# The second pass's two 4096x4096 layers as seven block products instead of eight

## What was changed

In the second pass each of the two layers is cut into 2x2 blocks: 2048 inputs by 2048 outputs for the weights, 2048 hidden units by 512 rows for the hidden values. One group makes 128 outputs of the upper and 128 of the lower half, for both halves of the rows, out of seven products of 16 matmuls; before, it took eight times 16. The operand sums of the hidden values are made once per layer (`asum`, five buffers), those of the weights in each group (five of 128x2048, into `wt[0]` and `wt[1]` in turn), both by VectorE. ScalarE copies two products out of PSUM, VectorE combines the products in six steps, ScalarE takes the Gelu of the four results. The second pass's weights are loaded by DMAs of GpSimd that convert from f32 to bf16 straight into six tiles `wt`, without staging or a cast by VectorE; this holds for the gate stage and the last layer too, which are computed as before. The first pass stays as it was.

```diff
+        asum = [at(f"asum{i}", 81920 + 16384 * i, 8192, BF16) for i in range(5)]
+        h11, h22 = at("h11", 65536, 8192, BF16), at("h22", 163840, 8192, BF16)
+        wt = [at(f"wt{i}", 180224 + 4096 * i, 2048, BF16) for i in range(6)]
+        m5, m2 = at("m5", 204800, 512, F32), at("m2", 206848, 512, F32)
+        silu2 = [at(f"silu2{i}", 163840 + 2048 * i, 512, F32) for i in range(2)]
...
-            n = min(hs + 4, 2 * NF - 1)
+            n = min(hs + 4, NF - 1)
...
+        def banks(G):
+            b = [0, 1, 2, 3]
+            for _ in range(G % 3):
+                b = [b[1], b[2], b[0], b[3]]
+            return [pf[i] for i in b]
+        prod = lambda G, i: 7 * G + i + 1
...
-                    load_weights(min(cast_end(NF * ch + hs) + 2, len(LOADS)))
                     if ch == 0:
+                        load_weights(min(cast_end(hs) + 2, len(LOADS)))
...
+            g.wait_ge(s_x2st, 128)
+            g.wait_ge(s_xps[1][0], 128)
+            for n in range(32):
+                if n >= 6:
+                    g.wait_ge(s_mm, mm_sub(1, 2 * (n - 6) + 1))
+                g.dma_start(wt[n % 6][:, :], fw[n]).then_inc(s_wt[n % 6], 16)
+                if 13 <= n < 17:
+                    y_add(0, 2 * (n - 13))
+                    y_add(0, 2 * (n - 13) + 1)
+            for G in range(2 * GRP):
+                stage2, m = divmod(G, GRP)
+                tile0 = 32 + 64 * stage2
+                for pos, block, sums in ((4, 2 * m + 1, 3), (2, 2 * (m + 16) + 1, 4), (3, 2 * m, 5), (5, 2 * (m + 16), 5)):
+                    if G:
+                        g.wait_ge(s_tsum, 5 * (G - 1) + sums)
+                    else:
+                        g.wait_ge(s_mm, mm_sub(1, 2 * (24 + pos) + 1))
+                    g.dma_start(wt[pos][:, :], fw[tile0 + block]).then_inc(s_wt[pos], 16)
...
+            def gate_sums(k):
+                v.wait_ge(s_hev, 64 + 2 * (k + 17))
+                if k == 0:
+                    v.wait_ge(s_yst[0], 128)
+                a11, a12, a21, a22 = row(TH0, k), row(K1, k), row(TH1, k), row(K1 + TH1, k)
+                v.tensor_tensor(flat(asum[0], k), a11, a12, ALU.add).then_inc(s_asum, 1)
+                v.tensor_tensor(flat(asum[1], k), a21, a22, ALU.add).then_inc(s_asum, 1)
+                v.tensor_tensor(flat(asum[2], k), a12, a22, ALU.subtract).then_inc(s_asum, 1)
+                v.tensor_tensor(flat(asum[3], k), a11, a22, ALU.add).then_inc(s_asum, 1)
+                v.tensor_tensor(flat(asum[4], k), a21, a11, ALU.subtract).then_inc(s_asum, 1)
+
+            def hidden_sums(i, k0, k1):
+
+                n = k1 - k0
+                h12 = hsl[:, K1 + 1024 * k0:K1 + 1024 * k1].rearrange("p (k c) -> p k c", c=1024)[:, :, 0:512]
+                h21 = hsl[:, 1024 * k0:1024 * k1].rearrange("p (k c) -> p k c", c=1024)[:, :, 512:1024]
+                a, d, dst = (b[:, 512 * k0:512 * k1].rearrange("p (k c) -> p k c", c=512) for b in (h11, h22, asum[i]))
+                in0, in1, op = ((a, h12, ALU.add), (h21, d, ALU.add), (h12, d, ALU.subtract), (a, d, ALU.add),
+                                (h21, a, ALU.subtract))[i]
+                if k0 == 0:
+                    v.wait_ge(s_prod, prod(GRP - 1, (0, 1, 4, 5, 6)[i]))
+                if k1 < 16:
+                    v.wait_ge(s_out, 4 * (GRP - 1))
+                elif i == 0:
+                    v.wait_ge(s_out, 4 * (GRP - 1) + 3)
+                else:
+                    v.wait_ge(s_out, 4 * GRP)
+                v.tensor_tensor(dst, in0, in1, op).then_inc(s_asum, n)
+
+            def weight_sum(G, i):
+                c = 5 * G + i
+                slot = wt[c % 2]
+                b22, b11, b21, b12 = wt[2], wt[3], wt[4], wt[5]
+                in0, in1, op = ((b21, b11, ALU.subtract), (b12, b22, ALU.subtract), (b21, b22, ALU.add),
+                                (b11, b22, ALU.add), (b11, b12, ALU.add))[i]
+                if i == 0:
+                    v.wait_ge(s_wt[4], wt_in(4, G))
+                    v.wait_ge(s_wt[3], wt_in(3, G))
+                if i == 1:
+                    v.wait_ge(s_wt[5], wt_in(5, G))
+                    v.wait_ge(s_wt[2], wt_in(2, G))
+                if c >= 2:
+                    v.wait_ge(s_prod, prod((c - 2) // 5, (2, 3, 4, 5, 6)[(c - 2) % 5]))
+                elif i == 0:
+                    v.wait_ge(s_mm, mm_sub(1, 63))
+                v.tensor_tensor(slot[:, :], in0[:, :], in1[:, :], op).then_inc(s_tsum, 1)
...
+            def combine21(G):
+                p0, p1, p2, p3 = banks(G)
+                v.wait_ge(s_prod, prod(G, 2))
+                v.wait_ge(s_copy, 2 * G + 2)
+                v.tensor_tensor(p1[:, :], p2[:, :], m2[:, :], ALU.add).then_inc(s_comb, 1)
+
+            def combine12(G):
+                p0, p1, p2, p3 = banks(G)
+                v.wait_ge(s_prod, prod(G, 3))
+                v.wait_ge(s_copy, 2 * G + 1)
+                v.tensor_tensor(p0[:, :], p3[:, :], m5[:, :], ALU.add).then_inc(s_comb, 1)
+
+            def combine11(G):
+                p0, p1, p2, p3 = banks(G)
+                v.wait_ge(s_prod, prod(G, 5))
+                ordered(v.tensor_tensor(m5[:, :], p0[:, :], m5[:, :], ALU.subtract))
+                v.tensor_tensor(p2[:, :], p2[:, :], m5[:, :], ALU.add).then_inc(s_comb, 1)
+
+            def combine22(G):
+                p0, p1, p2, p3 = banks(G)
+                v.wait_ge(s_prod, prod(G, 6))
+                ordered(v.tensor_tensor(m2[:, :], p3[:, :], m2[:, :], ALU.subtract))
+                v.tensor_tensor(p0[:, :], p0[:, :], m2[:, :], ALU.add).then_inc(s_comb, 1)
+
+            def hidden_group(G):
+                last, first = G == GRP - 1, G == GRP
+                weight_sum(G, 0)
+                weight_sum(G, 1)
+                if last:
+                    for k in range(0, 15, 3):
+                        hidden_sums(0, k, k + 3)
+                if first:
+                    for k in range(0, 15, 3):
+                        hidden_sums(2, k, k + 3)
+                    hidden_sums(2, 15, 16)
+                combine21(G)
+                weight_sum(G, 2)
+                if last:
+                    hidden_sums(1, 0, 3)
+                    hidden_sums(1, 3, 6)
+                if first:
+                    hidden_sums(3, 0, 3)
+                    hidden_sums(3, 3, 6)
+                combine12(G)
+                weight_sum(G, 3)
+                if last:
+                    for k in range(6, 15, 3):
+                        hidden_sums(1, k, k + 3)
+                if first:
+                    for k in range(6, 15, 3):
+                        hidden_sums(3, k, k + 3)
+                    hidden_sums(3, 15, 16)
+                weight_sum(G, 4)
+                if first:
...
+            def hidden_group(G):
+                stage2, m = divmod(G, GRP)
+                p0, p1, p2, p3 = banks(G)
+                a.wait_ge(s_prod, prod(G, 0))
+                if G:
+                    a.wait_ge(s_comb, 4 * (G - 1) + 3)
+                a.activation(m5[:, :], p0[:, :], AF.Copy, bias=0.0, scale=1.0).then_inc(s_copy, 1)
+                a.wait_ge(s_prod, prod(G, 1))
+                if G:
+                    a.wait_ge(s_comb, 4 * G)
+                a.activation(m2[:, :], p1[:, :], AF.Copy, bias=0.0, scale=1.0).then_inc(s_copy, 1)
+                for i, (src, half) in enumerate(((p1, 0), (p0, 1), (p2, 0), (p0, 1))):
+                    c = 64 + 32 * stage2 + m + 16 * half
+                    a.wait_ge(s_comb, 4 * G + i + 1)
+                    a.activation(OUTS[stage2][i](m), src[:, :], AF.Gelu, bias=0.0,
+                                 scale=scales[:, c:c + 1]).then_inc(s_out, 1)
...
+            def product(G, i, w, operand, bank, first):
+
+                for k in range(16):
+                    if G % GRP == 0 and k in (0, 15):
+                        if operand >= 5:
+                            if G == 0:
+                                t.wait_ge(s_hev, 128)
+                                t.wait_ge(s_out, 4 * GRP - (k == 0))
+                        elif G == 0:
+                            t.wait_ge(s_asum, 75 if k == 0 else 75 + operand + 1)
+                        elif operand == 0:
+                            t.wait_ge(s_asum, 80 + (15 if k == 0 else 31))
+                        elif operand == 1:
+                            t.wait_ge(s_asum, 80 + (30 if k == 0 else 32))
+                        else:
+                            t.wait_ge(s_asum, 80 + 16 * (operand + 1))
+                    rhs = flat(asum[operand], k) if operand < 5 else (in_a, in_d)[operand - 5][G // GRP](k)
+                    ins = t.matmul(bank[:, :], cut(w, k, 128), rhs, start=(first and k == 0), stop=(k == 15),
+                                   skip_group_check=not first)
+                ins.then_inc(s_prod, 1)
+
+            def hidden_group(G):
+                p0, p1, p2, p3 = banks(G)
+                if G == 0:
+                    t.wait_ge(s_hev, 128)
+                else:
```

(212 more changed lines are left out.)

7 lines of the change are left out of this document (5 added, 2 removed).

## The program it belongs to

```python
def _L0_ffn_ref(x, w1_w, w1_s, w2_w, w2_s, h1_w, h1_s, h2_w, h2_s, w3_w, w3_s):
    D_IN, D_HID = (1024, 4096)                    # weights are ternary: -1, 0, 1
    def _tlin(x, w, s):
        return jnp.einsum('bsi,oi->bso', x, w) * s
    h = jax.nn.silu(_tlin(x, w1_w, w1_s)) * _tlin(x, w2_w, w2_s)
    h = jax.nn.gelu(_tlin(h, h1_w, h1_s), approximate=False)   # 4096 x 4096
    h = jax.nn.gelu(_tlin(h, h2_w, h2_s), approximate=False)   # 4096 x 4096
    return _tlin(h, w3_w, w3_s)

x = L0_attn_x                                     # 4 x 4096 x 1024
x = x + _layernorm(_L0_attn_ref(_layernorm(x), ...))
x = x + _layernorm(_L0_ffn_ref(_layernorm(x), ...))
```

## Baseline

| | |
|---|---|
| Time, median of 2 runs | 3524.29 us (3516.07 to 3532.51) |
| The profiled execution's own time | 3340.17 us |
| Its span, slowest core | 3338.4 us (the eight: 3328.6 to 3338.4) |
| Mean granted TensorE clock, slowest core | 0.948 |
| TensorE busy | 3107.1 us, 93% |
| VectorE, ScalarE, GpSimd busy | 1132.3, 1089.3, 185.3 us |
| Chain that ended last | TensorE 87%, DMA 6%, VectorE 3% |
| HBM read, written | 456.59 MB, 33.03 MB |

### Its profile

How to read it: one execution, slowest core, us unless ns; L and a number is a source line. 1 busy time by engine, 2 the same in 40 slices (tenths; PEclk the granted TensorE clock), 3 DMA queues, 4 the chain that set the end, 5 groups by cost and what they waited for, 6 DMA issues and landing times.

```text
span 3338.4 us, 42713 instructions; the slowest of 8 cores (3328.6 to 3338.4 us)
## 1 busy us (share of the span) xinstructions
PE 3107.1 (93%) x15768; PEld 1462.8 (44%) x15768; DVE 1132.3 (34%) x1674; ACT 1089.3 (33%) x1610; POOL 185.3 (6%) x203
## 2 busy tenths in 40 slices
PE   4899666489999999999999999999999999999997
PEld 3557222134444444444444444444444444444443
DVE  5420455555543333333343332533111111111113
ACT  2333334256655555555552430322000000110002
POOL 1123000200000000000000110110000000000002
PEclk9999555789999999999999999999999999999999
DMA  9631564555566666666566555564443444444453
GB/s 292 210 107 49 127 125 107 156 145 163 178 179 163 172 165 172 179 164 180 167 160 234 192 205 183 173 218 164 152 152 151 151 151 151 151 151 151 152 196 113
DMA packets 308347, 546.95 MB, mean 164 GB/s; under 512 B 232816, under 2 KB 235760, under 8 KB 258992
## 3 DMA queue, kind: packets, MB, share of 16 engines
q1 hardware_dynamic: 297872, 515.38, 49.8%
q0 software_dynamic: 10272, 28.85, 2.6%
HBM read 456.59 MB, written 33.03 MB: 147 GB/s over the span
## 4 chain that ended last, share of the span: by engine, by line
PE 87%; DMA 6%; DVE 3%; issue 2%; SPq 2%; ACT 1%; DVEq 0%; POOLq 0%; POOL 0%; ACTq 0%
PE pf L1033 53%; PE pf L1013 13%; PE pf L1055 6%; PE pg L879 3%; DMA pta<-pa 3%; PE po_b L952 2%; PE ps_b L936 2%; DMA stage<-aw 2%; PE pf L967 2%; PE pg L916 1%; PE pg L900 1%; PE pg L910 1%; SPq L312 1%; PE ps_b L938 1%; PE po_a L952 1%
## 5 line engine op out<-in xcount | busy, mean ns | idle before, releaser
L1033 PE MATMUL pf<-hsl,ring 128*128 128x512 bf16 x4096 | 894.7, 379 | 0.0
L1033 PE MATMUL pf<-csl,ring 128*128 128x512 bf16 x4096 | 891.3, 379 | 0.0
L498 DVE CAST ring<-stage 128x2048 bf16<-128x2048 f32 x352 | 425.0, 1225 | 916.7 <-PE pf L1033 786.4
L1033 PEld LDWEIGHTS pf<-csl,ring 128*128 128x128 bf16 x4096 | 399.6, 98 | 475.3
L1033 PEld LDWEIGHTS pf<-hsl,ring 128*128 128x128 bf16 x4096 | 398.9, 98 | 468.3
L1013 PE MATMUL pf<-x2T,ring 128*128 128x512 bf16 x2048 | 449.3, 380 | 12.0 <-DMA x2T<-x2a 11.9
L1013 PEld LDWEIGHTS pf<-x2T,ring 128*128 128x128 bf16 x2048 | 199.6, 98 | 248.4 <-issue 15.5
L553 DVE TENSOR_REDUCE att<-ps_b 128x1 f32<-128x1024 f32 (+5 forms) x128 | 167.1, 1306 | 321.3 <-PE ps_b L938 321.3
L819 ACT ACTIVATE hsl<-pf,scales 128x512 bf16<-128x512 f32 x128 | 88.0, 687 | 480.0 <-PE pf L1033 479.4
L819 ACT ACT_TABLE_LOAD x114 | 146.3, 1283 | 278.6 <-PE pf L1033 278.4
L1055 PE MATMUL pf<-ring,hsl 128*128 128x512 bf16 x1024 | 221.3, 379 | 0.0
(11 more groups left out here) (98 smaller groups left out, 1758.6 us busy)
## 6 DMA issues: line engine op xcount, KB each, us to landing
stage<-fw SPq DMA_DIRECT2D x352, 1024.0 KB, 5.1
stage<-aw SPq DMA_DIRECT2D x32, 1024.0 KB, 7.6
lx<-x_kv SPq DMA_DIRECT2D x33, 512.0 KB, 6.9
qb<-q_d SPq DMA_DIRECT2D x16, 256.0 KB, 6.5
o_d<-oT POOLq DMA_DIRECT2D x16, 256.0 KB, 5.4
xresa<-x_own SPq DMA_DIRECT2D x8, 512.0 KB, 4.6
xp_d<-xresa POOLq DMA_DIRECT2D x8, 512.0 KB, 3.6
xresb<-x_own SPq DMA_DIRECT2D x8, 512.0 KB, 7.2
```

Source lines behind the costliest of these rows:

```text
L498: v.tensor_copy(dst, stage[p % 2][:, :]).then_inc(s_cast, 1)
L1033: ins = t.matmul(pf[2 * (m % 2) + th][:, :], cut(wt, k, 128), src[:, k * 1024 + th * 512:k * 1024 + th * 512 + 512], start=(k == 0), stop= ...
```

## A guess before measuring

TensorE alone was taken to set the end of the second pass: 110 us of saved matmuls less 13 us charged is about 97 us net, taken off the timed level; predicted 3424 us, range 3380 to 3490.

## Timing with the edit

The kernel now needs 3.0% less time.

| | before | after |
|---|---|---|
| Time, median of all runs of the comparison | 3348.31 us (10 runs, 3338.75 to 3595.16) | 3243.59 us (11 runs, 3241.68 to 3664.93) |
| Ratio to the kernel before | 1 | 0.970, 95% interval 0.9685 to 0.9716 |
| The profiled execution's own time | 3340.17 us | 3243.59 us |
| Span of core 1 | 3338.4 us | 3238.4 us |
| Granted clock, mean of core 1 | 0.948 | 0.946 |

The change makes the kernel faster by 3.0% (2.8 to 3.2), which on the profiled 3340 us is about 100 us. One thing is needed to read the level: in some executions the cores of one or both dies get a lower clock and take several per cent longer, and the two timed runs that stood ahead of the prediction (3516.07 and 3532.51 us) lay 5% above the 3338.75 us that the same kernel reaches; the ratios, and the times given for the experiments, leave such runs out.

What follows compares the result with a forecast made beforehand.

Steps and rivals of the forecast that it cites:

- 512 fewer matmuls on the engine that sets the end: Second pass, two layers: 3584 matmuls for 4096 on TensorE; the 512 saved at 0.2156 us each give 110 us.
- The net gain: Whole kernel: 110 us saved less 13 us charged, about 97 us; faster by over 2% given 0.71.
- the level that the gain was taken from: Whole kernel: gain subtracted from the timed median of 3524.29 us; timed runs 5% longer, so saved matmuls may be worth more.
- VectorE fits beside TensorE: Layer groups: 10 to 18 us of VectorE work within 24.1 us; tightest step 1.9 to 3.5 of 3.45 us, may just show.
- The boundary between the layers: Layer boundary: 80 more sums of 512 columns, 25 to 55 us, fall into two half-full groups (48 us); charged 10 us.
- Start and end, and the loads: Second pass: loads must land within some 8 us of issue, plain ones took 5.4; 3 us charged for start and end.
- The other side: converting loads that land in 12 us or more: GpSimd loads slowed by conversion or VectorE's sums: 32 groups wait about 4 us each, about 3540 us; slower by over 2%: 0.09.

## Review

### Why the prediction was right on the gain and wrong on the time

**The main cause: 512 fewer matmuls on the engine that sets the end.** The prediction took 512 x 0.2156 = 110 us off a stage that TensorE alone bounds at full clock. That is what happened. With one of the seven products computed twice, so that the two layers take 4096 matmuls again and all the rest of the change stays, the two layers took 894.9 us instead of 785.0 (109.9 us), and the kernel was at 1.0036 of the one before (1.0022 to 1.0049).

**The net gain: right, in part by luck.** The prediction charged 13 us against the 110 and forecast a net gain of about 97 us. Measured are a ratio of 0.970 (0.9685 to 0.9716), that is about 100 us of 3340, and in the second pass of core 1 96.7 us. The total of 13 us held because two of its parts were wrong in opposite directions, as said below.

**The step that failed: the level that the gain was taken from.** The prediction subtracted 97 us, and 3 more for matmuls that might be worth more there, from the timed median of 3524.29 us and gave 3424 us with a range of 3380 to 3490; the kernel took 3243.59 us. That median was of two runs only, 5% above the profiled execution of the same kernel (3340.17 us), and the prediction read the difference as something that would also hold after the change ("the saved matmuls may each be worth a little more there"). With eight more runs the kernel before has a median of 3348.31 us and a lowest time of 3338.75. From the profiled execution, 3340.17 - 97 = 3243 us would have been the forecast. Two numbers for one kernel that differ by 5% leave open which level the next kernel will show, and the range held only the one.

**VectorE fits beside TensorE: right, with room for one sum and not for two.** The prediction bounded a weight sum between 1.23 and 2.8 us, from a cast and from a sum out of PSUM. It took 1.22 us, the lower bound, so one combine and one sum took 1.9 us of the 3.45 us of a product, and TensorE had no gap inside a layer but one wait for a load. With each weight sum made twice (3.3 us in that step) the kernel took 3262 to 3265 us, 20 us more, about half of it at the layer boundary and most of the rest in small gaps of the first layer, about 0.5 us per group, over a third of which were waits for loads that the sums let out later. The Trainium skill, "VectorE: DVE Perf Modes", section "The perf-mode tier table", gives 1224 ns for a bf16 sum of two SBUF tensors of 2048 columns; this trace agrees with 1221 ns.

**The boundary between the layers: the right mechanism, the size over-estimated.** The prediction charged 10 us for 80 sums of 512 columns that fall into two groups. Done three at a time, 1536 columns took 0.95 us, a total of about 26 us, the lower end of its 25 to 55. TensorE paused 4.1 us there and then ran 3.4 us at half clock, 5.8 us together. With these sums cut to an eighth of their width the pause and the half clock were gone on every core, and on core 1 TensorE issued 511 matmuls in the 110 us around the boundary instead of 483.

**Start and end, and the loads: charged 3 us, cost 7.5 us.** At the start of the first layer the new order lets no product begin before the very last gate result is there, silu (0.70 us) and product (0.76 us) of the last block; before, TensorE waited for all but the last, whose product began at 2327.35 us when TensorE had been in the layer since 2326.24. That is a pause of 2.1 us and 1.7 us at half clock. One weight load came late, 2.0 us, and again 1.7 us; why it was late is not shown. The end cost nothing: from the last layer's first matmul to the end it is 127.9 us after and before. The two misses, 4 us too much at the boundary and 4.5 us too little here, nearly cancel, and only so did the total hold. What the prediction left out altogether was the clock behind a pause, 5.1 of the 13.3 us.

**The other side: converting loads that land in 12 us or more.** This did not happen. Their median landing was 5.1 to 6.9 us on the eight cores against 5.8 to 6.1 us for the plain loads before, inside the some 8 us that the order of the products leaves. Nor do VectorE's sums slow a load that GpSimd has issued: with the weight sums cut to an eighth, GpSimd's issue stayed at 530 ns and the median landing was 5.1 to 7.4 us; with the sums doubled it was 5.1 to 6.5 us. The Trainium skill, "SBUF — State Buffer", section "SBUF: two separate sides", says that descriptors of a GpSimd DMA are held up while VectorE runs in a 2-port mode; "VectorE: DVE Perf Modes", section "Why `tensor_tensor` can't do 2×_2P or 4×", says that a sum of two tensors never enters such a mode. By the two together these sums would not delay the loads, and these runs agree: over the eight cores the mean of the medians was 6.2 us after the change, 6.4 us with the narrow sums and 5.8 us with the doubled ones.

### What to carry to other kernels

Here one engine had no gap and a full clock, and work taken off it was worth its count times its price. In such a stage the question is whether the engines that take over the new work stay inside the shortest step between two products, here 1.9 us of 3.45. Look for the losses at the seams, where a stage's last results are waited for and where once-per-layer work bunches up, and add to a pause of 2 us or so the slow stretch of the clock that mostly stood behind it here. Before a forecast is put on a timed level, check it against the profiled execution: the gap of 5% between the two was nothing that the change would inherit, and the range should hold both levels as long as that is not known.

### What the runs showed of the hardware

- After the start, boundary and load pauses of core 1 (2.1, 2.2 and 2.0 us at the longest) TensorE ran 3.41 us at half clock each time, beginning 0.3 to 1.1 us after the pause, a loss of 1.7 us nearly as large as the pause itself; matmuls then started every 0.42 us instead of 0.2158. On other cores and executions a pause of 0.4 or 0.8 us had no such stretch behind it, and one of 2.1 us (core 3 with the hidden sums narrowed) had none either, so the length of the pause alone does not decide it.
- A sum of two bf16 tensors in SBUF took 0.42 us for 512 columns, 0.95 us for 1536 and 1.22 us for 2048; one with f32 operands in PSUM and SBUF took 0.70 us for 512.
- A converting load of 1 MB to 0.5 MB landed about as fast as a plain load of 1 MB (medians by core of 5.1 to 6.9 us against 5.8 to 6.1 us), and GpSimd spent 0.53 us on its issue, against the 1.23 us that VectorE's cast had taken.
